# SyncE's order at the head of a query chunk: two block transposes ahead of the query store, two more ahead of the staged values and the output store

## The chip, the cores and the metric

One core of a Trainium2 chip. The metric is the device time of the whole kernel in microseconds; the median of repeated runs counts.

## What is computed

An attention layer over 4 images of 256 channels and 64x64 pixels, then a frequency-split convolution layer:

```python
# layer 0
q = einsum('qc,bcn->bqn', Wq, xf); k = einsum('qc,bcn->bqn', Wk, xf); v = einsum('vc,bcn->bvn', Wv, xf)   # q, k: 32 channels
attn = softmax(einsum('bqn,bqm->bnm', q, k) * scale, axis=-1)                # 4096 x 4096 for each image
out = einsum('bvm,bnm->bvn', v, attn)
x = gamma[0] * einsum('oc,bchw->bohw', Wo, out) + x
# layer 1, on 8x8 patches p of x
low = mean of 2x2 pixels of p;  high = p - up2(low)
low = prelu(bn(mag_w @ low + mag_b));  hs = concat(high, roll(high, 1, axis=2))
high = prelu(bn(phase_w @ hs + phase_b))[:, :C]
out = up2(low) + high
```

## The kernel before

The queries go in 32 chunks of 512, eight for each image, one `turn` of every engine for each. A chunk weighs the values against 16 direct tiles of probabilities (computed with keys on the partitions: `ph`, `pl`) and 16 kept blocks ("slots", computed with queries on the partitions while the maxima were taken, held in `saved`), alternately: tile 0, slot 0, tile 1, slot 1, and so on. A kept block becomes probabilities on ScalarE and a rounded-off rest on VectorE (`pq`), is turned by one DMA transpose that SyncE issues (`pt`, a ring of four), and is then weighed on TensorE. Beside this, TensorE projects the next image's keys, queries and values (tasks "kq" and "u", in the chunks of the first three images, plan FULL), and runs the convolution of the chunk before. SyncE's queue is in order: a wait in front of one transfer holds all that follow, and its order is that of `turn` in the SyncE block. The last image's chunks (plans LAST and FINAL) project nothing and store no query or value.

Of the kernel before, what the change touches and what calls it, by code (L numbers as in the profile page):

```python
# [80 lines left out]
def steps_with_maxima(steps, negmax_after=1):  # L81

    left = list(MAXIMA)
    t = 3
    while left:
        for _ in range(2 if t in DOUBLE else 1):
            j, m = left.pop(0)
            assert m not in TURNED or t > LOW_AT[slot_of(j, m)]
            steps.setdefault(t, []).append(("max", j, m))
        t += 1  # L90
    steps[t - 1 + negmax_after] = [("negmax",)]
    return steps
# [3 lines left out]
FULL = Plan(steps_with_maxima({0: [("kq",), ("u", 0)], 2: [("u", 1)], 5: [("y", 0)], 6: [("y", 1)], 20: [("low", 0)],  # L96
                               21: [("low", 1)], 22: [("high", 0)], 24: [("high", 1)]}, negmax_after=2))
# [11 lines left out]
def attention_conv(nc, x, wqk, wv, wo, phase_w, mag_w, params, gamma, alpha, out, q_dram):  # L109
# [7 lines left out]
    with ctx:  # L117
# [123 lines left out]
        def emptied(eng, plan, g, *tasks):  # L241

            for task in tasks:
                n = plan.number[task]
                eng.wait_ge(m_free[n % 2], use(plan, g, n) + 1)
# [79 lines left out]
        def _(sp):  # L325
# [13 lines left out]
            def fetch_q(slot):  # L339

                for s in range(3):
                    src = q_dram[slot] if isinstance(slot, int) else q_dram[slot].rearrange("k q n -> (k q) n")
                    sp.dma_start(qraw[s * DQK:(s + 1) * DQK, :], src).then_inc(qraw_loaded, 16)
# [22 lines left out]
            def turn_slot(g, k):  # L366

                sp.wait_ge(slot_low, NK * g + k + 1)
                sp.wait_ge(k_weighed, NK * g + k + 1)
                sp.sem_inc(turn_seen, 1)  # L370
                sp.dma_start_transpose(pt[:, k % RING, :, :], pq[:, k % RING, :, :].rearrange("p v n -> p (v n)"))\
                    .then_inc(turned[k % RING], 16)
# [6 lines left out]
            def load_direct_u(g, m):  # L379

                sp.wait_ge(d_weighed, ND * g + ND + SUB * (m + 1))
                load_u(m)

            def load_turned_u(g, m):

                sp.wait_ge(k_weighed, NK * g + slot_of(SUB - 1, m) + 1 + RING)
                load_u(m)

            def turn(g, parity, c, plan, scans, ends_image=False):
                slot = c if isinstance(c, int) else ds(c, 1)  # L390
                flat = (lambda dram: dram[slot]) if isinstance(c, int) else (lambda dram: dram[slot].rearrange("k q n -> (k q) n"))
                if plan is FULL:

                    sp.wait_ge(x_split[0], EVEN_FIRST + g)
                    gk = (g + 1 + NCH) % ALL
                    sp.dma_start(xb[:, :, :], x_v[ds(gk // NCH, 1), ds(gk % NCH, 1)]).then_inc(xb_loaded, 16)
                    sp.wait_ge(qsave_ready, NCH + g + 1)
                    sp.dma_start(flat(q_dram), qsave[96:128, :]).then_inc(qsave_free, 16)
                turn_slot(g, 0)
                if plan is not FINAL:  # L400

                    sp.wait_ge(qst_ready, g + 2)
                    if plan is FULL:
                        sp.wait_ge(qsave_free, 16 * (NCH + g + 2))
                    fetch_q((c + 2) % NCH if isinstance(c, int) else ds((c + 2) % NCH, 1))
                turn_slot(g, 1)
                if plan is FULL:
                    emptied(sp, plan, g, ("u", 1))
                    sp.dma_start(flat(uh_dram), uh_next_flat[:, :]).then_inc(u_stored, 16)
                    sp.dma_start(flat(ul_dram), ul_next_flat[:, :]).then_inc(u_stored, 16)  # L410
                sp.wait_ge(out_ready, g + 1)
                gp = (g + (ALL - 2)) % ALL
                sp.dma_start(out_v[ds(gp // NCH, 1), ds(gp % NCH, 1)], z[:, :, :]).then_inc(out_stored, 16)
                turn_slot(g, 2)
                turn_slot(g, 3)

                emptied(sp, plan, g, ("y", 1))
                if scans:
                    gs = (g + 2 * NCH) % ALL
                    sp.dma_start(xr[:, :, :], x_v[ds(gs // NCH, 1), ds(gs % NCH, 1)]).then_inc(xs_loaded, 16)  # L420
                else:
                    sp.dma_start(xr[:, :, :], x_v[ds(g // NCH, 1), ds(g % NCH, 1)]).then_inc(xr_loaded, 16)
                turn_slot(g, 4)
                turn_slot(g, 5)
                if ends_image:
                    load_direct_u(g, 0)
                turn_slot(g, 6)
                if ends_image:
                    load_turned_u(g, TURNED[0])
                turn_slot(g, 7)  # L430
                turn_slot(g, 8)
                turn_slot(g, 9)
                if ends_image:
                    load_direct_u(g, 1)
                turn_slot(g, 10)
                if ends_image:
                    load_turned_u(g, TURNED[1])
                turn_slot(g, 11)
                if scans:
                    sp.wait_ge(xs_scanned, g + 2)  # L440
                    sp.dma_start(xr[:, :, :], x_v[ds(g // NCH, 1), ds(g % NCH, 1)]).then_inc(xr_loaded, 16)
                turn_slot(g, 12)
                turn_slot(g, 13)
                if ends_image:
                    load_direct_u(g, 2)
                turn_slot(g, 14)
                if ends_image:
                    load_turned_u(g, TURNED[2])
                turn_slot(g, 15)
                if ends_image:  # L450
                    load_direct_u(g, 3)
                    sp.wait_ge(u_stored, 32 * g + 64)
                    sp.sem_inc(turn_seen, 1)
                    load_turned_u(g, TURNED[3])

            turns(sp, turn, image_end=lambda g, parity, c, scans: turn(g, parity, c, FULL, scans, ends_image=True))
            sp.wait_ge(out_ready, ALL + 1)
            sp.dma_start(out_v[B - 1, NCH - 2], z[:, :, :]).then_inc(out_stored, 16)
# [824 lines left out]
```

## Time and profile before

| | |
|---|---|
| median of 3 runs | 2585.84 us (2582.44 to 2586.84) |
| the profiled execution | 2587.44 us, span 2585.6 us |
| TensorE busy | 2265.7 us (88%) |
| VectorE busy | 1767.0 us (68%) |
| ScalarE busy | 1443.2 us (56%) |
| GpSimd busy | 741.9 us (29%) |
| chain that ended last | TensorE 51%, VectorE 16%, DMA 12% (all of it `pt<-pq`), issue 9%, ScalarE 8%, SyncE's queue 3% |
| a transpose of a kept block, from issue to landing | 3.1 us (median of 512) |

The busy times are of single engines and overlap. The chain is followed back from the last instruction to what released it at each step. In timelines a row is: start, duration in us, engine, line, operation, tiles, and in brackets how long the engine was idle just before and what ended that.

### The profile page before, as it was taken

What the parts mean: (1) busy time and instruction counts of PE and PEld (TensorE: products, weight loads), DVE (VectorE), ACT (ScalarE), POOL (GpSimd) and SP (SyncE); (2) the same over time, 40 slices, a digit from 0 to 9 for tenths busy, and PEclk for the clock granted to TensorE, in tenths of its full rate; (3) what the DMA queues carried; (4) which work ended last, traced back from release to release, by engine and by line L of the source; (5) the groups of instructions that cost most, each with busy time, mean ns of one, the idle gap of its engine ahead of it and who ended that gap; (6) DMA issues with size and microseconds to landing.
All of it is one profiled execution on the core that took longest, in us unless ns stands there. A gap on an engine that the chain in (4) does not pass through costs nothing.

```text
span 2585.6 us, 48131 instructions
## 1 busy us (share of the span) xinstructions
PE 2265.7 (88%) x16373; PEld 1797.5 (70%) x16373; DVE 1767.0 (68%) x3395; ACT 1443.2 (56%) x2547; POOL 741.9 (29%) x891
## 2 busy tenths in 40 slices
PE   5789888889888998888898889988888998888897
PEld 4577766677767776667776767766676777777776
DVE  6767676677676676766766766767667766776664
ACT  3455555555655555555656555555555656555564
POOL 3313232233232232321323322323213222222231
PEclk8899999999999999999999999999999999999998
DMA  4333443334554344444354343334335433333342
GB/s 153 95 85 79 93 97 89 85 81 94 127 123 96 75 92 90 93 93 89 78 138 110 90 89 67 83 81 93 85 81 130 81 76 76 80 78 78 76 81 54
DMA packets 596621, 235.05 MB, mean 91 GB/s; under 512 B 547072, under 2 KB 548352, under 8 KB 596576
## 3 DMA queue, kind: packets, MB, share of 16 engines
q1 hardware_dynamic: 596576, 234.51, 41.0%
q8 instruction: 22, 0.36, 0.1%
q14 instruction: 23, 0.19, 0.0%
HBM read 67.67 MB, written 32.53 MB: 39 GB/s over the span
## 4 chain that ended last, share of the span: by engine, by line
PE 51%; DVE 16%; DMA 12%; issue 9%; ACT 8%; SPq 3%; DVEq 0%; ACTq 0%; POOL 0%; POOLq 0%
DMA pt<-pq 12%; PE M L481 9%; PE O L644 7%; PE M L518 6%; PE O L646 6%; PE O L645 6%; PE O L630 4%; PE O L632 4%; DVE pq L1062 4%; PE O L631 4%; DVE saved L954 4%; PE S L589 3%; DVE pl L1057 3%; ACT pq L769 2%; ACT p L761 1%
## 5 line engine op out<-in xcount | busy, mean ns | idle before, releaser
L758 ACT ACTIVATE ph<-S 128x512 f16<-128x512 f32 x512 | 306.3, 598 | 842.4 <-PE S L589 842.4
L644 PE MATMUL O<-uh,pt 128*128 128x257 f16 x2048 | 580.7, 284 | 201.2 <-DMA pt<-pq 198.0
L630 PE MATMUL O<-uh,ph 128*128 128x257 f16 x2048 | 568.3, 278 | 16.0 <-DVE pl L1057 15.7
L646 PE MATMUL O<-uh,pt 128*128 128x257 f16 x2048 | 574.0, 280 | 0.0
L645 PE MATMUL O<-ul,pt 128*128 128x256 f16 x2048 | 569.8, 278 | 0.0
L954 DVE TENSOR_SCALAR_CACHE_REDUCE saved<-M 128x512 f32<-128x512 f32 x512 | 344.1, 687 | 329.0 <-PE M L518 327.6
L632 PE MATMUL O<-uh,pl 128*128 128x257 f16 x2048 | 560.4, 274 | 0.0
L631 PE MATMUL O<-ul,ph 128*128 128x256 f16 x2048 | 559.4, 273 | 0.0
L769 ACT ACTIVATE pq<-saved,nbias 128x512 f16<-128x512 f32 x512 | 370.8, 724 | 161.8 <-DVE nbias L963 161.8
L518 PE MATMUL M<-kst,qst 96*128 (+1 forms) x1024 | 428.0, 444 | 23.8 <-DVE saved L954 15.1
L1057 DVE TENSOR_TENSOR pl<-p,ph 128x512 f16<-128x512 f32 x512 | 408.3, 797 | 32.4 <-ACT p L761 32.4
L644 PEld LDWEIGHTS O<-uh,pt 128*128 128x128 f16 x2048 | 202.4, 99 | 326.1 <-DMA pt<-pq 236.0
L1062 DVE TENSOR_TENSOR pq<-saved,pq 128x512 f16<-128x512 f32 x512 | 374.8, 732 | 26.6 <-ACT saved L770 25.4
L950 DVE TENSOR_REDUCE pmax<-M 128x1 f32<-128x512 f32 (+1 forms) x512 | 341.1, 684 | 69.6 <-PE M L518 67.0
L770 ACT ACTIVATE saved<-saved,nbias 128x512 f32<-128x512 f32 x512 | 368.9, 721 | 0.0
L761 ACT ACTIVATE p<-S 128x512 f32<-128x512 f32 x512 | 305.6, 597 | 0.0
L630 PEld LDWEIGHTS O<-uh,ph 128*128 128x128 f16 x2048 | 200.6, 98 | 144.9 <-issue 85.7
L295 POOL TENSOR_TENSOR zneg<-y 128x256 f32<-128x256 f32 x64 | 49.4, 793 | 702.8 <-DVE y L1069 702.8
L589 PE MATMUL S<-qcur,kst 128*128 128x512 f32 x512 | 245.8, 490 | 3.3 <-DVE qcur L972 2.4
L1231 POOL TENSOR_TENSOR zlow<-zlow,zlneg 128x256 f32<-128x256 f32 x32 | 35.6, 1112 | 739.1 <-DVE zneg L1077 739.1
L518 PEld LDWEIGHTS M<-kst,qst 96*128 96x128 f32 x1024 | 186.7, 192 | 61.0 <-issue 24.0
L646 PEld LDWEIGHTS O<-uh,pt 128*128 128x128 f16 x2048 | 202.6, 99 | 33.2
(161 smaller groups left out, 3164.3 us busy)
## 6 DMA issues: line engine op xcount, KB each, us to landing
xr<-in_x SPq DMA_DIRECT2D x53, 512.0 KB, 3.8
out_y<-z SPq DMA_DIRECT2D x33, 512.0 KB, 3.1
xb<-in_x SPq DMA_DIRECT2D x25, 512.0 KB, 3.7
pt<-pq SPq DMA_TRANSPOSE x512, 3.1
qraw<-q_scratch SPq DMA_DIRECT2D x99, 64.0 KB, 1.9
uh_scratch<-uh_next SPq DMA_DIRECT2D x24, 257.0 KB, 3.2
uh<-uh_scratch SPq DMA_DIRECT2D x24, 257.0 KB, 3.3
ul_scratch<-ul_next SPq DMA_DIRECT2D x24, 256.0 KB, 3.0
```

The source lines that it names most:

```text
L518: return nc.tensor.matmul(bank[:, :], qst[0:96, j * 128:(j + 1) * 128], kst[0:96, keys_at], start=True, stop=True)
L630: nc.tensor.matmul(O[j][:, 0:UW], ph[:, i % 4, q], uh[:, i, :], start=(i == 0), stop=False)
L631: nc.tensor.matmul(O[j][:, 0:C], ph[:, i % 4, q], ul[:, i, :], start=False, stop=False)
L632: ins = nc.tensor.matmul(O[j][:, 0:UW], pl[:, i % 4, q], uh[:, i, :], start=False, stop=(i == ND - 1 and j < SUB - 1))
L644: nc.tensor.matmul(O[j][:, 0:UW], pt[:, k % RING, i, :], uh[:, t, :], start=False, stop=False)
L645: nc.tensor.matmul(O[j][:, 0:C], pt[:, k % RING, i, :], ul[:, t, :], start=False, stop=False)
L646: ins = nc.tensor.matmul(O[j][:, 0:UW], pt[:, k % RING, SUB + i, :], uh[:, t, :], start=False, stop=(ends and i == SUB - 1))
L769: nc.scalar.activation(pq[:, k % RING, 0, :], saved[:, k, :], ACT.Exp, scale=SCALE, bias=bias)
L770: nc.scalar.activation(saved[:, k, :], saved[:, k, :], ACT.Exp, scale=SCALE, bias=bias).then_inc(slot_probs, 1)
L954: nc.vector.tensor_scalar(saved[:, slot_of(j, m), :], bank[:, :], 0.0, None, ALU.add, ALU.max, accum_out=pmax[:, j, m:m + 1]).then_inc(fre ...
L1057: nc.vector.tensor_tensor(pl[:, i % 4, :], p32[:, i % 2, :], ph[:, i % 4, :], ALU.subtract).then_inc(lo_ready, 1)
L1062: nc.vector.tensor_tensor(pq[:, k % RING, 1, :], saved[:, k, :], pq[:, k % RING, 0, :], ALU.subtract).then_inc(slot_low, 1)
```

## The change

In every chunk SyncE issues the transposes of slots 0 and 1 before the store of the new queries and the fetch of the queries of the chunk after the next; those of slots 2 and 3 before the store of the staged values (`uh_next`, `ul_next`) and the output store; that of slot 4 before the load of `xr`. Waits and transfers are otherwise the same, and so are the other engines' programs.

```diff
                     sp.wait_ge(x_split[0], EVEN_FIRST + g)
                     gk = (g + 1 + NCH) % ALL
                     sp.dma_start(xb[:, :, :], x_v[ds(gk // NCH, 1), ds(gk % NCH, 1)]).then_inc(xb_loaded, 16)
+                turn_slot(g, 0)
+                turn_slot(g, 1)
+                if plan is FULL:
                     sp.wait_ge(qsave_ready, NCH + g + 1)
                     sp.dma_start(flat(q_dram), qsave[96:128, :]).then_inc(qsave_free, 16)
-                turn_slot(g, 0)
                 if plan is not FINAL:
 
                     sp.wait_ge(qst_ready, g + 2)
                     if plan is FULL:
                         sp.wait_ge(qsave_free, 16 * (NCH + g + 2))
                     fetch_q((c + 2) % NCH if isinstance(c, int) else ds((c + 2) % NCH, 1))
-                turn_slot(g, 1)
+                turn_slot(g, 2)
+                turn_slot(g, 3)
                 if plan is FULL:
                     emptied(sp, plan, g, ("u", 1))
                     sp.dma_start(flat(uh_dram), uh_next_flat[:, :]).then_inc(u_stored, 16)
@@ -411,8 +414,7 @@
                 sp.wait_ge(out_ready, g + 1)
                 gp = (g + (ALL - 2)) % ALL
                 sp.dma_start(out_v[ds(gp // NCH, 1), ds(gp % NCH, 1)], z[:, :, :]).then_inc(out_stored, 16)
-                turn_slot(g, 2)
-                turn_slot(g, 3)
+                turn_slot(g, 4)
 
                 emptied(sp, plan, g, ("y", 1))
                 if scans:
@@ -420,7 +422,6 @@
                     sp.dma_start(xr[:, :, :], x_v[ds(gs // NCH, 1), ds(gs % NCH, 1)]).then_inc(xs_loaded, 16)
                 else:
                     sp.dma_start(xr[:, :, :], x_v[ds(g // NCH, 1), ds(g % NCH, 1)]).then_inc(xr_loaded, 16)
-                turn_slot(g, 4)
                 turn_slot(g, 5)
```

## Rows read from the trace of the kernel before

**Rows 1.** Waits on the whole core: engine, line, releaser: total us, times, longest us.
```profile
PE O L644 <- DMA pt<-pq: 198.0, 89, 4.6
```

**Rows 2.** Timeline of the head of one FULL chunk, from 1044 us on.
```profile
1044.07 0.78 DVE L1062 TENSOR_TENSOR pq<-saved,pq 128x512 f16<-128x512 f32 x1
...
1050.48 0.36 SPq L398 DMA_DIRECT2D q_scratch<-qraw  x1
...
1051.09 1.25 SPq L371 DMA_TRANSPOSE pt<-pq  x1
...
1051.85 0.68 DVE L1062 TENSOR_TENSOR pq<-saved,pq 128x512 f16<-128x512 f32 x1
...
1054.20 0.28 PE L644 MATMUL O<-uh,pt 128*128 128x257 f16 x1 [3.97 <-DMA pt<-pq]
...
1066.68 0.28 PE L644 MATMUL O<-uh,pt 128*128 128x257 f16 x1 [2.34 <-DMA pt<-pq]
```

**Rows 3.** Stretch behind that chunk's first wait; the column before DMA share is granted clock.
```profile
1056.50:1062.00 5.50, 5.50 (x41) 4.82 (x39) 2.09 (x4) 2.88 (x5) 0.00 (x0) 0.85 0.31 68
```

## The prediction

> At the head of a chunk TensorE is bound by the turned blocks: 198.0 us over the run, 89 waits [rows 1]. In the FULL chunk shown, slot 0's values are complete at 1044.85, but its transpose stands behind the query store, which waits for ScalarE, and leaves only at 1051.09; TensorE idles 3.97 us for it. Slot 2 stands behind the value and output stores and costs 2.34 us [rows 2].
>
> The change takes both reasons away. Slot 0 then leaves about 6 us earlier, and its wait goes. Slot 1 cannot leave before its values, at 1052.53, and lands some 3.1 us later, about 1055.6; TensorE, no longer held, would come to it a little earlier, so I leave a wait of about 0.6 us there and, by the same reckoning, about 1.1 us at slot 2 [rows 2]. Those 1.7 us in 24 FULL chunks keep 41 us of the 198, so 157 go [rows 1]. Behind the first wait the granted clock is 0.85 for 5.5 us, 0.8 us a chunk; without the wait up to 20 us more may come back [rows 3]. What moves back, the query, value and output stores, has most of a chunk until its buffers are wanted. The sum is 157 to 177 us; since ScalarE and VectorE must also run earlier for TensorE to keep its lead, and some of that will not follow, I take 155.
>
> The strongest way to the other side is that the stores, now later and close together, collide with the transposes of slots 4 to 7: should all 198 us return there and each of 32 chunks add 0.7 us, the time would be 2608 us.
>
> I predict 2431 us, with a range of 2395 to 2490 us; faster by over 0.2% 0.94, within 0.2% 0.03, slower 0.03.

## The result and the profile after

The median fell from 2585.84 to 2395.59 us (2395.06 to 2397.09), 190 us; the ratio is 0.9268, interval 0.9247 to 0.9289. The time lies inside the range of 2395 to 2490 us, at its lower edge; the forecast was a gain of 155 us.

The waits on TensorE for a turned block, of the whole run (engine, line, releaser: total us, times, longest us; against [rows 1]; one line has been added ahead of it, so line 644 is now 645):

```profile
PE O L645 <- DMA pt<-pq: 58.1, 63, 4.7
```

The other part of the gain is in the busy time itself. From the page after, the engines' busy time, and from the trace the span and the mean granted clock of the core (0.964 before):

```profile
PE 2214.0 (92%) x16373; PEld 1759.2 (73%) x16373; DVE 1765.1 (74%) x3395; ACT 1443.1 (60%) x2547; POOL 742.3 (31%) x891
```

```profile
core 0: 2395.3 us, clock 0.988
```

TensorE runs the same 16373 matmuls in 51.7 us less (2265.7 before). Waits 139.9 less and busy time 51.7 less are 191.6 us; the span is 190.3 us shorter. Those two terms close the account.

The head of a FULL chunk after the change, from its timeline (to be read beside [rows 2]):

```profile
969.13 0.78 DVE L1063 TENSOR_TENSOR pq<-saved,pq 128x512 f16<-128x512 f32 x1
970.02 1.25 SPq L371 DMA_TRANSPOSE pt<-pq  x1
...
976.91 0.68 DVE L1063 TENSOR_TENSOR pq<-saved,pq 128x512 f16<-128x512 f32 x1
977.71 1.23 SPq L371 DMA_TRANSPOSE pt<-pq  x1
...
979.24 0.38 SPq L401 DMA_DIRECT2D q_scratch<-qraw  x1
...
980.80 0.28 PE L645 MATMUL O<-uh,pt 128*128 128x257 f16 x1 [0.83 <-DMA pt<-pq]
...
981.24 1.27 SPq L343 DMA_DIRECT2D qraw<-q_scratch  x3
...
981.33 0.68 DVE L1063 TENSOR_TENSOR pq<-saved,pq 128x512 f16<-128x512 f32 x1
...
982.71 3.03 SPq L371 DMA_TRANSPOSE pt<-pq  x2
...
985.86 0.28 PE L645 MATMUL O<-uh,pt 128*128 128x257 f16 x1 [1.03 <-DMA pt<-pq]
```

Slot 0 leaves 0.1 us after VectorE has finished its values (969.91) and no wait for it is left. Slot 1 leaves 0.1 us after its values (977.59) and lands 3.1 us later, at 980.80: what is left there, 0.83 us, is set by VectorE and not by SyncE's order. Slot 2 keeps 1.03 us, and part of that is still SyncE's order: its values are complete at 982.01, but its transpose leaves at 982.71, behind the fetch of the queries (981.24), which itself waited for the query store, now issued later, to land.

Granted clock, from the busy time by stretch. The columns are the stretch, its length, then busy us and instructions of PE, PEld, DVE, ACT and POOL, then the granted clock, DMA share and GB/s. Before, the chunk of [rows 2], from its first wait on; [rows 3] is the stretch that follows the last line here:

```profile
1050.00:1054.20 4.20, 0.23 (x4) 0.01 (x1) 3.32 (x5) 2.47 (x5) 0.00 (x0) 1.00 0.41 78
1054.20:1056.50 2.30, 2.30 (x13) 1.80 (x14) 0.00 (x0) 0.00 (x0) 0.00 (x0) 0.61 0.32 84
```

Before, a chunk of the last image, its wait for slot 1 and what follows:

```profile
2289.00:2293.50 4.50, 0.26 (x1) 0.00 (x0) 1.63 (x3) 0.99 (x2) 0.00 (x0) 1.00 0.59 128
2293.50:2300.00 6.50, 6.47 (x41) 5.17 (x42) 2.53 (x5) 2.31 (x4) 0.00 (x0) 0.74 0.41 103
```

After, the head of a FULL chunk:

```profile
1038.60:1053.20 14.60, 12.96 (x99) 11.03 (x100) 9.97 (x21) 12.49 (x23) 4.17 (x6) 1.00 0.37 84
1053.20:1058.20 5.00, 4.03 (x31) 3.11 (x31) 5.00 (x9) 2.30 (x4) 0.00 (x0) 1.00 0.46 95
1058.20:1064.00 5.80, 5.74 (x47) 4.67 (x47) 3.94 (x6) 2.38 (x5) 2.68 (x3) 1.00 0.77 233
```

The clock has two levels, 1.2 and 2.4 GHz, and a figure between 0.5 and 1 is a mixture of the two over the stretch. Before, it falls behind the long wait at the head of a chunk: of the 23 waits of 3.69 to 4.60 us at slot 0 in FULL chunks, 22 were followed by a lower clock, and so were all six of 4.24 to 4.27 us at slot 1 in the last image. After, no such wait is left in a steady chunk (one that is not the first of its image), and the clock stays at 1.00 there. Where a new image begins, long waits remain (4.69, 2.87 and 2.49 us at slot 0 of the second, third and fourth image), and behind the longest the clock still falls to 0.50:

```profile
685.30 0.40 PE L645 MATMUL O<-uh,pt 128*128 128x257 f16 x1 [4.69 <-DMA pt<-pq]
```

```profile
685.30:687.60 2.30, 2.30 (x11) 1.63 (x12) 1.01 (x2) 0.00 (x0) 0.00 (x0) 0.50 0.62 115
```

### The profile page after: what moved, and what is told of

Same layout as the page of the kernel before. It is cut to its first block, busy times and chain, and to the rows that moved or that the text cites. A ratio compares the mean times of both kernels' runs of the same rounds, so it can differ in the third digit from the quotient of the medians.

```text
span 2395.3 us, 48131 instructions
## 1 busy us (share of the span) xinstructions
PE 2214.0 (92%) x16373; PEld 1759.2 (73%) x16373; DVE 1765.1 (74%) x3395; ACT 1443.1 (60%) x2547; POOL 742.3 (31%) x891
## 4 chain that ended last, share of the span: by engine, by line
PE 53%; DVE 16%; DMA 11%; issue 10%; ACT 6%; SPq 3%; POOL 1%; DVEq 0%; ACTq 0%; POOLq 0%
PE M L482 9%; DMA pt<-pq 9%; PE M L519 7%; PE O L645 7%; PE O L647 6%; PE O L646 6%; PE O L631 5%; PE O L633 4%; PE O L632 4%; DVE pq L1063 4%; DVE saved L955 4%; PE S L590 3%; DVE pl L1058 3%; DMA q_scratch<-qraw 2%; ACT pq L770 2%
## 5 line engine op out<-in xcount | busy, mean ns | idle before, releaser
L645 PE MATMUL O<-uh,pt 128*128 128x257 f16 x2048 | 569.4, 278 | 63.3 <-DMA pt<-pq 58.1
L647 PE MATMUL O<-uh,pt 128*128 128x257 f16 x2048 | 560.1, 273 | 0.0
L646 PE MATMUL O<-ul,pt 128*128 128x256 f16 x2048 | 556.9, 272 | 0.0
L645 PEld LDWEIGHTS O<-uh,pt 128*128 128x128 f16 x2048 | 199.0, 97 | 185.2 <-DMA pt<-pq 108.8
L590 PE MATMUL S<-qcur,kst 128*128 128x512 f32 x512 | 236.3, 472 | 3.3 <-DVE qcur L973 2.4
L647 PEld LDWEIGHTS O<-uh,pt 128*128 128x128 f16 x2048 | 198.2, 97 | 29.4
L633 PEld LDWEIGHTS O<-uh,pl 128*128 128x128 f16 x2048 | 200.5, 98 | 25.1
```

Of the source, the lines that this page charges most:

```text
L633: ins = nc.tensor.matmul(O[j][:, 0:UW], pl[:, i % 4, q], uh[:, i, :], start=False, stop=(i == ND - 1 and j < SUB - 1))
L645: nc.tensor.matmul(O[j][:, 0:UW], pt[:, k % RING, i, :], uh[:, t, :], start=False, stop=False)
L646: nc.tensor.matmul(O[j][:, 0:C], pt[:, k % RING, i, :], ul[:, t, :], start=False, stop=False)
L647: ins = nc.tensor.matmul(O[j][:, 0:UW], pt[:, k % RING, SUB + i, :], uh[:, t, :], start=False, stop=(ends and i == SUB - 1))
```

## The experiments

Main theory: SyncE's queue holds finished blocks behind transfers that are not ready, and each long wait also takes the clock down. Two questions separate it from its rivals: does each move save what its own wait cost, and is the lower clock made by the wait? Each kernel was timed beside the kernel before, which took 2582.6 us beside the first four and 2579.37 us beside the last two; the ratios and gains below are against these. In the code, "..." stands for lines left out.

### Slot 0 alone ahead of the query store

```diff
+                turn_slot(g, 0)
+                if plan is FULL:
                     sp.wait_ge(qsave_ready, NCH + g + 1)
                     sp.dma_start(flat(q_dram), qsave[96:128, :]).then_inc(qsave_free, 16)
-                turn_slot(g, 0)
```

> The kernel before with slot 0's transpose alone put ahead of the query store; slot 1 stays behind the fetch of the queries, all else as before. Theory A (the wait belongs to whatever transpose the queue holds up): slot 0's 3.97 us go, but the fetch still leaves at about 1054.3 in the chunk shown and slot 1 at about 1055.7, landing at 1058.8, while TensorE would come to it at about 1055; so most of the wait comes back at slot 1, some 3 to 4 us, and the clock still falls behind it. Time 2560 to 2586 us, ratio 0.99 to 1.00. Theory B (slot 0's lateness is the cost by itself): 3.97 us of wait and 1.7 us of clock go in 24 chunks, time about 2450 us, ratio 0.947.

Measured: 2529.78 us, ratio 0.9805 (0.9773 to 0.9836), 53 us less. Its wait and stretches (timeline, then busy time by stretch):

```profile
1026.81 1.28 SPq L343 DMA_DIRECT2D qraw<-q_scratch  x3
1028.30 1.26 SPq L371 DMA_TRANSPOSE pt<-pq  x1
...
1031.43 0.40 PE L645 MATMUL O<-uh,pt 128*128 128x257 f16 x1 [3.96 <-DMA pt<-pq]
```

```profile
1031.40:1033.70 2.30, 2.27 (x11) 1.64 (x12) 0.00 (x0) 0.00 (x0) 0.00 (x0) 0.50 1.02 352
1033.70:1039.00 5.30, 5.30 (x35) 3.92 (x34) 3.18 (x5) 2.30 (x4) 0.00 (x0) 0.75 0.53 99
```

Neither time was met. The place was theory A's: slot 0's 3.97 us return as 3.96 us at slot 1, behind the fetch, with the clock at 0.50 after it. What A missed is that slot 2's wait vanished: while TensorE waits for slot 1, slot 2's block has time to come. The waits for turned blocks fell from 198.0 to 146.5 us over the run; the 52 us are about the waits at slot 2, not the one that was attacked.

### Slots 0 and 1 ahead, slots 2 to 4 as before

```diff
+                turn_slot(g, 0)
+                turn_slot(g, 1)
+                if plan is FULL:
                     sp.wait_ge(qsave_ready, NCH + g + 1)
                     ...
-                turn_slot(g, 0)
                 ...
-                turn_slot(g, 1)
```

> The kernel before with the transposes of slots 0 and 1 ahead of the query store and the fetch; slots 2, 3 and 4 stay where they were, behind the value and output stores. Theory A (queue order, stall by stall): the first wait of the FULL chunks and that of slot 1 in the last image's eight chunks go, with their clock; slot 2 still leaves behind the stores and waits some 2.5 to 4 us, so 70 to 100 us of the 190 are not got. Time 2465 to 2500 us, ratio 0.953 to 0.967; the clock is near 1.00 in most of the run. Theory B (the moved stores, not slots 0 and 1, carry the gain): less than 40 us, over 2545 us.

Measured: 2518.97 us, ratio 0.9757 (0.9730 to 0.9785), 64 us less. The wait for slot 1 is 0.85 us, and slot 2's has grown to 3.85 us (timeline, then the stretches behind it):

```profile
1043.17 0.39 SPq L414 DMA_DIRECT2D out_y<-z  x1
1043.76 3.02 SPq L371 DMA_TRANSPOSE pt<-pq  x2
...
1047.63 0.39 PE L645 MATMUL O<-uh,pt 128*128 128x257 f16 x1 [3.85 <-DMA pt<-pq]
```

```profile
1047.60:1050.00 2.40, 2.37 (x12) 1.66 (x13) 0.00 (x0) 0.00 (x0) 0.00 (x0) 0.50 0.24 44
1050.00:1056.00 6.00, 6.00 (x48) 4.82 (x46) 4.65 (x7) 3.56 (x7) 3.72 (x5) 0.95 0.43 115
```

Outside both ranges: the wait went where theory A said, but the expected clock near 1.00 did not come; the fall moved with the wait.

### Slots 2, 3 and 4 ahead of their transfers, slots 0 and 1 as before

```diff
                 turn_slot(g, 1)
+                turn_slot(g, 2)
+                turn_slot(g, 3)
                 if plan is FULL:
                     emptied(sp, plan, g, ("u", 1))
                     ...
-                turn_slot(g, 2)
-                turn_slot(g, 3)
+                turn_slot(g, 4)
                 ...
-                turn_slot(g, 4)
                 turn_slot(g, 5)
```

> The kernel before with the transposes of slots 2 and 3 ahead of the value and output stores and slot 4's ahead of the load of xr; slots 0 and 1 stay as before. Theory A: the waits at slot 2 (2.34 us) and slot 4 (0.67 us) go in 24 chunks, 50 to 72 us, and the first wait with its fall of the clock stays; time 2514 to 2535 us, ratio 0.972 to 0.98, and with the run that moves slots 0 and 1 alone the two gains add up to nearly the 190 us of the whole change. Theory B (the later transposes only inherit a lateness that the first wait makes, and move it on): same time as before, ratio 0.995 to 1.00.

Measured: 2527.9 us, ratio 0.9786 (0.9755 to 0.9817), 55 us less, inside theory A's range of time. Slot 0 still waits 3.95 us. But the two halves of the change, this run and the one before it, do not add up: 64 and 55 us against 190, where theory A had them add up to nearly all of it.

### TensorE kept busy in the first wait

```diff
                     else:
+                        if i == (0 if plan is FULL else 1):
+                            for _ in range(30):
+                                nc.tensor.matmul(O[0][:, 0:UW], zero[:, :], uh[:, 0, :], start=False, stop=False)
                         weigh_slot(g, i)
                         ...
```

> The kernel before with 30 matmuls of a zero tile (adding nothing to the sum) put into TensorE's order right in front of slot 0 in the FULL chunks and of slot 1 in the last image's chunks, about 3.3 us of work inside the wait of some 4 us; order of SyncE as before. Theory A (the lower clock behind the wait is made by TensorE's idleness): the wait for the transpose falls to under 1 us there, the granted clock behind it stays at 1.00, and the time falls by 1.7 us in each of 32 chunks, 35 to 55 us: 2530 to 2550 us, ratio 0.979 to 0.987, although nothing arrives earlier. Theory B (the lower clock comes from elsewhere, for instance the kind of work that follows): clock as before, time 2580 to 2600 us, ratio 0.998 to 1.005.

Measured: 2568.11 us, ratio 0.9945 (0.9929 to 0.9961): 15 us less, under half of what theory A gave, and a time in neither theory's range. The stretches of one FULL chunk, from the wait for slot 0 on:

```profile
1045.50:1049.70 4.20, 3.52 (x33) 2.89 (x32) 3.32 (x5) 2.45 (x5) 0.00 (x0) 1.00 0.41 78
1049.70:1052.00 2.30, 2.30 (x20) 2.11 (x21) 0.00 (x0) 0.54 (x2) 0.00 (x0) 1.00 0.26 85
1052.00:1057.60 5.60, 5.60 (x46) 4.41 (x45) 3.22 (x6) 3.68 (x8) 0.00 (x0) 1.00 0.51 140
1057.60:1061.10 3.50, 0.95 (x8) 0.63 (x5) 2.33 (x4) 0.97 (x2) 0.00 (x0) 0.97 1.06 268
1061.10:1063.40 2.30, 2.27 (x11) 1.63 (x12) 0.00 (x0) 0.00 (x0) 0.00 (x0) 0.50 0.29 52
```

The clock behind slot 0 is 1.00, where it was 0.61; but it falls to 0.50 behind the wait for slot 2, which is now 2.58 us. In this chunk the fall had moved. Over the run it moved in part: of the 22 waits of 2.35 to 3.08 us at slot 2 in FULL chunks 15 were followed by a lower clock, where before it was 4 of 21 (1.92 to 2.77 us). The last experiment fills this wait too.

### The whole change with slot 1 alone put back

```diff
                 turn_slot(g, 0)
-                turn_slot(g, 1)
                 if plan is FULL:
                     ...
                     fetch_q((c + 2) % NCH if isinstance(c, int) else ds((c + 2) % NCH, 1))
+                turn_slot(g, 1)
                 turn_slot(g, 2)
                 turn_slot(g, 3)
```

> The whole change, with slot 1's transpose alone put back behind the fetch of the queries; slot 0 stays ahead of the query store, slots 2, 3 and 4 ahead of the stores. Theory A (one hold that is left brings back a whole stall of some 4 us with its stretch of lower clock, since TensorE only comes to it earlier): the wait for transposes is 130 to 150 us, TensorE's busy time 2255 to 2265 us, and the time 2505 to 2535 us, so nearly two thirds of the change's gain is lost with this one of five moves. Theory B (each move saves what its own wait cost): lost are slot 1's waits in the last image, some 4.3 us and 1.7 us of clock in seven chunks, and under 1 us in the others; time 2435 to 2460 us.

Measured: 2528.23 us, ratio 0.9795 (0.9768 to 0.9823), 51 us less: theory A's. The page's busy line and the waits for turned blocks of this kernel:

```profile
PE 2268.6 (90%) x16373; PEld 1791.3 (71%) x16373; DVE 1769.7 (70%) x3395; ACT 1443.1 (57%) x2547; POOL 742.6 (29%) x891
```

```profile
PE O L645 <- DMA pt<-pq: 135.7, 44, 4.6
```

The total wait was as theory A had it, and the busy time 4 us above its range. With slot 1 behind the fetch it does not matter where slot 0 stands: 2528.23 us here, 2527.9 us with both behind (ratios 0.9795 and 0.9786).

### TensorE kept busy in both waits

Against the kernel with the first wait filled:

```diff
                         if i == (0 if plan is FULL else 1):
                             for _ in range(30):
                                 ...
+                        if i == 2 and plan is FULL:
+                            for _ in range(18):
+                                nc.tensor.matmul(O[0][:, 0:UW], zero[:, :], uh[:, 0, :], start=False, stop=False)
```

> The kernel before with 30 matmuls of a zero tile in front of slot 0 (FULL) or slot 1 (last image), and another 18, about 2.0 us, in front of slot 2 in the FULL chunks, where the run with 30 alone left a wait of 2.58 us and the lower clock behind it. Nothing arrives earlier than before. Theory A (the lower clock follows the long idle stretch, whichever it is): no stretch under 1.00 is left in a steady chunk, TensorE's busy time without the zero matmuls is 2210 to 2225 us, and the time 2525 to 2550 us, 35 to 60 us under before. Theory B (something else takes the clock down at the head of a chunk): a stretch of lower clock appears again later in the chunk, and the time stays at that of the run with 30 alone, 2560 to 2575 us.

Measured: 2554.0 us, ratio 0.9896 (0.9864 to 0.9928), 25 us less. Ten chunks' worth of this kernel in one stretch, and the zero matmuls (line, operation | busy, mean ns | idle before):

```profile
900.00:1700.00 800.00, 757.37 (x5755) 606.47 (x5754) 558.54 (x1067) 464.72 (x821) 247.34 (x290) 1.00 0.42 94
```

```profile
L681 PE MATMUL O<-uh,zero 128*128 128x257 f16 x960 | 110.9, 273 | 0.0
...
L684 PE MATMUL O<-uh,zero 128*128 128x257 f16 x432 | 51.7, 274 | 0.0
```

No lower clock is left in these chunks; where an image begins, some is (0.50 for 2.3 us, behind a wait of 3.67 us at the second). Of 2366.0 us of TensorE's busy time 162.6 are zero matmuls; the rest, 2203.4 us, is 62 us less than before (7 us under theory A's range). The time lies 4 us above A's range, since the zero matmuls (162.6) and the waits left (65.0) take 30 us more than the 198.0 us of waits that they replace. Theory B is out: the clock stayed up although SyncE's order was the old one.

## Why the prediction was right, and where its sum was off

**The direction and the mechanism were right.** The argument was that SyncE's in-order queue held finished blocks behind the query store and behind the value and output stores, and that TensorE idled for them. After the change a finished block of slot 0 leaves within 0.1 us, where it had stood for 6 us, and TensorE's waits for turned blocks fell from 198.0 to 58.1 us. That, 139.9 us, is the main cause of the 190 us. With the transpose of slot 1 alone put back behind the fetch of the queries, 77.6 us of these waits returned and the kernel took 2528.23 us.

**The second cause, the clock, was sized too small.** The forecast read one stretch behind the first wait, that for slot 0 (5.5 us at a granted clock of 0.85), and allowed 0 to 20 us for it. Measured, TensorE's busy time for the same matmuls fell by 51.7 us. Two terms had been left out: the 2.3 us right behind the wait, at a granted clock of 0.61 (0.9 us, as much again), and the last image's chunks, 6.5 us at 0.74 (1.7 us each). An estimate from those rows, taken for every chunk, (0.8 + 0.9) x 24 + 1.7 x 7, is 53 us. That the idle wait makes the lower clock was shown by keeping SyncE's old order and filling the two long waits of a chunk with matmuls of zeros: the clock of a steady chunk then stayed at 1.00, TensorE's other work took 2203.4 us instead of 2265.7, and the kernel 2554.0 us against 2579.37 for the kernel before beside it. The Trainium skill, page "TensorE: Matmul & The Clock Gate", Part 1 ("The HAM clock gate"), says that the throttled state is the default and that activity releases it; these traces agree, with 0.50 behind a wait of 3.96 us (slot 0's transpose alone moved) and 1.00 over the 800 us read where the waits were filled.

**The waits that stay were sized well in a steady chunk (one that is not the first of its image) and left out elsewhere, and the discount was not needed.** The forecast kept 1.7 us a chunk at slots 1 and 2, 41 us in all. In the chunk whose timeline was read 1.86 us stayed (0.83 and 1.03). But 58.1 us stayed in all: 17.4 of them lie in the first chunk of each of the first three images and in the last image's chunks, with one wait of 4.69 us at the start of the second image, and for these the forecast kept nothing. Its reason for slot 2 was incomplete too: part of that wait is SyncE's order still, since the fetch of the queries now waits for the later query store and holds slot 2's finished block 0.7 us. Below its sum of 157 to 177 us it then went to 155, in case ScalarE and VectorE would not follow; they did, since TensorE's idle time other than these waits was 121.9 us before and 123.2 us after (span less busy time less waits).

Together: 140 us of waits instead of 157 and 52 of clock instead of 0 to 20, so 190 instead of 155. That the time fell inside the range, by 0.6 us, is in part luck: the two misses partly cancel, and with the forecast's own 157 us of waits and the 52 of clock it would have been 2377 us, below the range.

**The forecast's picture of separate waits was the real gap.** It added up waits slot by slot, which came out well only because the whole change removed nearly every hold at once. Done in parts, the change gives much less:

| what was moved | time, us | less than the kernel before beside it, us | TensorE's waits for turned blocks, us | TensorE busy, us | the long wait left in a FULL chunk |
|---|---|---|---|---|---|
| nothing | 2585.84 | | 198.0 | 2265.7 | slot 0, 3.97 us (and slot 2, 2.34 us) |
| slot 0 | 2529.78 | 53 | 146.5 | 2260.1 | slot 1, 3.96 us |
| slots 0 and 1 | 2518.97 | 64 | 140.4 | 2254.1 | slot 2, 3.85 us |
| slots 2, 3 and 4 | 2527.9 | 55 | 139.6 | 2263.3 | slot 0, 3.95 us |
| all but slot 1 | 2528.23 | 51 | 135.7 | 2268.6 | slot 1, 4.15 us |
| all | 2395.59 | 190 | 58.1 | 2214.0 | none (0.83 and 1.03 us) |

The waits and busy times are those of each kernel's profiled execution. Each partial kernel gains 51 to 64 us and keeps one wait of about 4 us with its lower clock behind it, at whichever slot is held back first; the later waits shrink while TensorE stands there. The last hold to go is worth over 130 us, from 2528.23 to 2395.59 us for slot 1 alone, of which about 78 are waits and 55 clock (135.7 - 58.1 and 2268.6 - 2214.0). In the forecast slot 1 was only a place where something might be left over; that it stood behind the fetch of the queries, which made the wait of 4.26 us in a chunk of the last image, was not in its account. The moves of slots 3 and 4 were not tried one by one.

**The way to the other side did not come.** The stores, now later and closer together, were to make the transposes of slots 4 to 7 late. In the chunk read TensorE has no wait at these slots, over the run its waits at slots 4 to 7 are 5 us against 18 before, and the output store lands in 2.9 us (median) against 3.1 before.

## What to carry to other kernels

On an in-order issue queue, put what the critical engine needs next ahead of transfers whose wait ends later and whose result nobody is waiting for yet; and look for all holds of a stretch at once, since removing some of them may only move the wait to the next one. Sum a stall as its idle time plus what the clock loses in the whole stretch behind it, read from the granted clock of narrow stretches and in every kind of chunk. A part of such a change that gains little by itself is no proof that it is worth little in the whole.

## What was not expected of the hardware

In the kernel with the old order and the first wait filled by matmuls of zeros, two waits of one length, 2.58 us at slot 2, were followed in one chunk by 2.3 us at a clock of 1.00 and in another at 0.50 (the columns end with granted clock, DMA share and GB/s):

```profile
904.90:907.20 2.30, 2.30 (x19) 1.94 (x20) 0.09 (x1) 0.45 (x1) 0.00 (x0) 1.00 0.29 52
1061.13:1063.43 2.30, 2.30 (x11) 1.62 (x12) 0.00 (x0) 0.00 (x0) 0.00 (x0) 0.50 0.27 49
```

In the kernel before, two waits of 2.34 us at the same slot differ in the same way; the first row is the chunk shown ahead of the prediction:

```profile
1066.68:1072.00 5.32, 5.32 (x44) 4.52 (x45) 3.11 (x5) 2.30 (x4) 2.26 (x3) 1.00 0.31 73
1303.38:1305.68 2.30, 2.30 (x13) 1.80 (x14) 0.00 (x0) 0.00 (x0) 0.00 (x0) 0.60 0.28 51
```

Over the run a lower clock followed 15 of the 22 waits of 2.35 to 3.08 us at slot 2 with the first wait filled, and 4 of the 21 waits of 1.92 to 2.77 us before. Removing a long stall thus handed part of the lower clock on to a shorter one behind it, which had also grown a little. The length of that wait alone does not decide it; what else does was not tried.
